# Running maxima on 32 partitions and an output bias as a matmul in a latent attention stage

### What does this kernel compute?

```python
ln = layernorm(latents, ln_l_g, ln_l_b)
q = ln @ Wq.T
kv = concatenate([xn @ Wkv.T, ln @ Wlkv.T], axis=1)
...
attn = einsum('bhid,bhjd->bhij', rmsnorm(q) * SCALE, rmsnorm(k))
attn = where(full_mask, attn, -finfo.max)
attn = softmax(attn, axis=-1)
out = einsum('bhij,bhjd->bhid', attn, v)
...
return out @ Wo.T + bo        # x = x + this
```

### Which lines change?

The buffer of maxima shrinks from 128 to 32 columns, so that its transpose has 32 partitions; the diagonal form and the shift matmul use those 32 partitions, with an all-ones block of 32 rows as weights. The output bias is no longer added on GpSimd: a matmul of a one-row buffer of ones with the bias row opens the accumulation of the output projection. The step `bo` and its semaphore go; the addition to `x` waits for the normed copy instead.

```diff
--- before.py
+++ after.py
@@ -219,7 +219,7 @@
         "PE": "T+0 m+0 K+2 w-1 y-2 f+0 L^-9 Z^-11 R^-10 P+5 C^10 o-1 s+2 X^9",
         "ACT": "cp+4 ln^10 hc^8 ax^8 zn^-11 cn^11 sq+4 hx^8 kh+2 e+0 rp^-17 zk^-11 v+5 oc-1 EX^-10 ac^10",
         "DVE": "mx^13 zs^-8 sp+0 d+2 M+1 n-1 a-2 u+3 ss+4 kl+2 zm^-5 PL^-10 R1^-9 GG^-11 mc^13",
-        "POOL": "lc^6 lx^5 ql+0 iv+2 rs^11 sc-20 zr^-7 bo^8",
+        "POOL": "lc^6 lx^5 ql+0 iv+2 rs^11 sc-20 zr^-7",
     },
 }
 
@@ -1523,11 +1523,11 @@
     TR, PL, PC, KT, S, T, O, M = ps
     cr, cols = sb["const_r"], sb["cols"]
     ident, ident_r = sb["ident"][:, :], cr[:, C_ID:C_ID + P]
-    diag = sb["const"][:, 0:HL]
+    diag = sb["const"][0:32, 0:HL]
     c = C_HEAD - N_CONST_R
     head_rows = sb["const"][:, c:c + HL]
     ctx_g, ctx_b, lat_g, lat_b, q_gamma, k_gamma = (cols[:, COL_LATENT + n:COL_LATENT + n + 1] for n in range(6))
-    bo = sb["rows"][:, R_LATENT:R_LATENT + P]
+    bo = sb["rows"][0:1, R_LATENT:R_LATENT + P]
     router_b = sb["rows"][:, R_ROUTER1:R_ROUTER1 + E1]
     PB = 2 * GB
     table = lambda c, n: sb["const"][:, c - N_CONST_R:c - N_CONST_R + n]
@@ -1603,11 +1603,11 @@
         q_heads = buf("q_heads", [P, HL, P])
         q_hi, q_lo, k_hi, k_lo = ([buf(f"{w}{i}", [P, 2 * P], F32R) for i in range(4)]
                                   for w in ("q_hi", "q_lo", "k_hi", "k_lo"))
-        maxes = buf("maxes", [P, P])
-        neg_max = buf("neg_max", [P, HL, P], F32R)
+        maxes = buf("maxes", [P, 32])
+        neg_max = buf("neg_max", [32, HL, P], F32R)
         probs = [buf(f"probs{i}", [P, 2, HL * P]) for i in range(2)]
         recip, heads = buf("recip", [P, HL]), buf("heads", [P, HL, DL])
-        o_t = [buf(f"o_t{i}", [P, P]) for i in range(2)]
+        o_t, one = [buf(f"o_t{i}", [P, P]) for i in range(2)], buf("one", [1, P])
 
         z_stats, z_mean_var = buf("z_stats", [P, GB, 6]), [buf(f"z_mean_var{i}", [P, GB, 2]) for i in range(2)]
         z_var_eps, z_rstd = buf("z_var_eps", [P, GB]), [buf(f"z_rstd{i}", [P, GB]) for i in range(2)]
@@ -1652,7 +1652,7 @@
         filled, var_done, rstd_done, rstd_made = sem("filled"), sem("var_done"), sem("rstd_done"), sem("rstd_made")
         lo_done, inverse_done, q_lo_done, c_normal = (sem("lo_done"), sem("inverse_done"), sem("q_lo_done"),
                                                       sem("c_normal"))
-        ctx_loaded, passed, biased = sem("ctx_loaded"), sem("passed"), sem("biased")
+        ctx_loaded, passed = sem("ctx_loaded"), sem("passed")
 
         z_stats_done, z_mean_done, z_var_done = sem("z_stats_done"), sem("z_mean_done"), sem("z_var_done")
         z_rstd_done, z_shift_done = sem("z_rstd_done"), sem("z_shift_done")
@@ -1662,7 +1662,7 @@
         second_done, labelled, placed = sem("second_done"), sem("labelled"), sem("placed")
         scattered, listed = [sem(f"scattered{i}") for i in range(4)], sem("listed")
         early_step, listed_early = sem("early_step"), sem("listed_early")
-        SETUP, FILLED = 6, 19
+        SETUP, FILLED = 6, 20
         SENT = 16 * 2 * GB
 
         tiles = relu_experts(nc, ctx, tile_sem, sb, ps, t["w_ffn1"], routed, returned, out, listed_early, listed,
@@ -1799,12 +1799,12 @@
             def transpose_max(n):
                 pe.wait_ge(max_done, n + 1)
                 m_free(pe, "m", n)
-                pe.transpose(M[:, 0:P], maxes[:, :], ident).then_inc(max_transposed, 1)
+                pe.transpose(M[0:32, 0:P], maxes[:, :], ident).then_inc(max_transposed, 1)
 
             def shift(n):
                 pe.wait_ge(neg_max_done, n + 1)
                 for i in range(2):
-                    mm = pe.matmul(T[:, i * 2 * P:(i + 1) * 2 * P], cr[:, C_FULL:C_FULL + P],
+                    mm = pe.matmul(T[:, i * 2 * P:(i + 1) * 2 * P], cr[0:32, C_ONES:C_ONES + P],
                                    neg_max[:, :, :].rearrange("p h q -> p (h q)"), start=False, stop=i == 1)
                 mm.then_inc(shifted, 1)
 
@@ -1827,7 +1827,8 @@
             def out_project(n):
                 pe.wait_ge(o_t_done, n + 1)
                 m_free(pe, "y", n)
-                pe.matmul(M[:, 0:P], o_t[n % 2][:, :], wo, start=True, stop=True).then_inc(out_projected, 1)
+                pe.matmul(M[:, 0:P], one[:, :], bo, start=True, stop=False)
+                pe.matmul(M[:, 0:P], o_t[n % 2][:, :], wo, start=False, stop=True).then_inc(out_projected, 1)
 
             pe.wait_ge(setup_steps, SETUP)
             pe.wait_ge(masks_made, 1)
@@ -2034,15 +2035,15 @@
 
             def add_output(n):
                 dve.wait_ge(out_projected, n + 1)
-                dve.wait_ge(biased, n // GB + 1)
+                dve.wait_ge(x_normal, n // GB + 1)
                 dve.tensor_tensor(x_of(n), M[:, 0:P], x_of(n), ALU.add).then_inc(x_added, 1)
 
             def spread_max(n):
                 dve.wait_ge(max_transposed, n + 1)
                 if n > 0:
                     dve.wait_ge(shifted, n)
-                dve.tensor_tensor(neg_max[:, :, :], M[:, 0:P].unsqueeze(1).broadcast_to([P, HL, P]),
-                                  diag.unsqueeze(2).broadcast_to([P, HL, P]), ALU.mult).then_inc(neg_max_done, 1)
+                dve.tensor_tensor(neg_max[:, :, :], M[0:32, 0:P].unsqueeze(1).broadcast_to([32, HL, P]),
+                                  diag.unsqueeze(2).broadcast_to([32, HL, P]), ALU.mult).then_inc(neg_max_done, 1)
 
             def divide(n):
                 dve.wait_ge(weighted, n + 1)
@@ -2306,11 +2307,6 @@
                 pool.wait_ge(rstd_made, G + 1)
                 pool.tensor_tensor(shift_ln[:, :], shift_ln[:, :], rstd[:, :], ALU.mult).then_inc(rstd_done, 1)
 
-            def add_bias(G):
-                pool.wait_ge(x_normal, G + 1)
-                x = X[:, G * GT:(G + 1) * GT].rearrange("p (b d) -> p b d", d=P)
-                pool.tensor_tensor(x, x, bo.unsqueeze(1).broadcast_to([P, GB, P]), ALU.add).then_inc(biased, 1)
-
             def input_lo(name, G):
                 pool.wait_ge(hi_done, rounded["hx" if name == "X" else "hc", G])
                 if G > 1:
@@ -2363,6 +2359,7 @@
             pool.memset(masked[:, :], MASKED).then_inc(filled, 1)
             for x in v:
                 pool.memset(x[:, :, :, DL:DL + 1], 1.0).then_inc(filled, 2)
+            pool.memset(one[:, :], 1.0).then_inc(filled, 1)
             pool.wait_ge(filled, FILLED)
             pool.wait_ge(ready["blank"], 16)
             for step, i in steps("POOL"):
@@ -2370,7 +2367,7 @@
                     input_lo(step[1].upper(), i)
                 else:
                     {"rs": reciprocal_deviations, "iv": invert, "ql": query_lo, "zr": row_deviations,
-                     "sc": scatter, "bo": add_bias}[step](i)
+                     "sc": scatter}[step](i)
             tiles_gpsimd(pool)
 
         @block.sync
```

### What does the profiler show before the change?

One profiled execution on the slowest core, in us unless ns is written; L12 is line 12 of the kernel. 1 busy time (PEld: TensorE's weight loads), 2 busy tenths in 40 slices (PEclk: granted clock), 3 DMA queues, 4 the chain that ended last, 5 costly groups with the idle time before them and its releaser, 6 DMA issues. The chain is left out here.

```text
span 1374.3 us, 34060 instructions
## 1 busy us (share of the span) xinstructions
PE 1162.7 (85%) x12667; PEld 884.9 (64%) x12667; DVE 878.9 (64%) x2024; ACT 675.9 (49%) x1304; POOL 786.4 (57%) x885
## 2 busy tenths in 40 slices
PE   1899999788888886899969999995699887499992
PEld 0577776555555555566646777774588886388882
DVE  3478887569999994766536666664589877322223
ACT  1244554334544532455435455444789754255551
POOL 3677786446555551444346665552878686765452
PEclk9999999779999998799969999998799998599996
DMA  9920000000000000000000000000000000476665
GB/s 345 381 87 2 2 3 2 15 15 16 15 16 21 10 9 2 0 1 1 1 0 2 3 2 3 2 3 11 21 7 13 9 25 32 128 216 205 196 189 187
DMA packets 51570, 75.45 MB, mean 55 GB/s; under 512 B 13118, under 2 KB 31683, under 8 KB 51152
## 3 DMA queue, kind: packets, MB, share of 16 engines
q1 hardware_dynamic: 43344, 60.57, 13.7%
q0 software_dynamic: 4544, 8.47, 1.8%
q10 hardware_dynamic: 3520, 4.23, 0.9%
HBM read 40.37 MB, written 31.70 MB: 52 GB/s over the span
## 5 line engine op out<-in xcount | busy, mean ns | idle before, releaser
L597 DVE TENSOR_REDUCE maxes<-bank 128x8 f32<-128x1024 f32 x192 | 234.5, 1222 | 56.1 <-PE bank L396 54.5
L524 ACT ACTIVATE self_probs<-bank 128x1024 f32<-128x1024 f32 x128 | 129.1, 1022 | 46.0 <-PE bank L428 45.5
L1475 POOL DMA_INDIRECT returned<-relu_y,relu_slots x78 | 76.3, 978 | 67.9 <-DVE relu_y L1451 51.5
L531 ACT ACTIVATE self_neg_max<-bank 128x512 fp32r<-128x512 f32 x64 | 38.2, 596 | 155.5 <-PE bank L442 155.5
L738 POOL TENSOR_TENSOR self_k_hi_m<-self_kq_hi,const 128x512 fp32r<-128x512 f32 x64 | 66.5, 1039 | 80.3 <-ACT self_kq_hi L552 80.3
L1412 ACT ACTIVATE relu_hidden<-bank,cols 128x256 f32<-128x256 f32 x156 | 73.8, 473 | 76.7 <-PE bank L1371 76.7
L1371 PE MATMUL bank<-latent_kq,relu_w_tile 128*128 128x256 f32 x312 | 94.8, 387 | 0.5 <-DVE latent_kq L1445 0.5
L1379 PE MATMUL bank<-relu_hidden,relu_w_tile 128*128 128x256 f32 x312 | 93.1, 381 | 0.0
L607 DVE RECIPROCAL self_recip<-bank 128x128 f32<-128x128 f32 x64 | 61.2, 957 | 31.6 <-PE bank L455 29.3
L603 DVE TENSOR_SCALAR bank<-bank 128x1024 f32<-128x1024 f32 x64 | 78.2, 1224 | 3.3 <-PE bank L416 3.3
L1445 DVE COPY latent_kq<-bank 128x256 f32<-128x256 f32 x39 | 16.6, 425 | 99.5 <-PE bank L1361 97.2
(11 more groups left out here) (393 smaller groups left out, 3486.6 us busy)
## 6 DMA issues: line engine op xcount, KB each, us to landing
relu_w_tile<-in_w_ffn SPq DMA_DIRECT2D x39, 512.0 KB, 3.5
routed<-blank SPq DMA_DIRECT2D x1, 19760.0 KB, 60.8
relu_slots<-routed SPq DMA_DIRECT2D x39, 130.0 KB, 3.1
x_all<-in_x SPq DMA_DIRECT2D x8, 256.0 KB, 8.3
x_before<-x_all SPq DMA_DIRECT2D x8, 256.0 KB, 2.3
relu_back<-returned SPq DMA_DIRECT2D x4, 512.0 KB, 7.9
latent_mask_rows<-returned ACTq DMA_DIRECT2D x4, 512.0 KB, 8.5
self_ctx_in<-in_ctx SPq DMA_DIRECT2D x8, 192.0 KB, 2.5
```

Source lines behind the costliest of these rows:

```text
L524: act.activation(probs[n % 2][:, 2 * pair:2 * pair + 2, :, :].rearrange("p u j q -> p (u j q)"), T[:, 2 * pair * GT:(2 * pair + 2) * GT], ...
L597: dve.tensor_reduce(out.rearrange("p j u -> p u j"), S.rearrange("p (u j k) -> p u j k", u=2, j=U), AX.X, ALU.max, negate=True).then_inc(m ...
L1475: pool.indirect_dma_start(returned[:, :], bass.IndirectOffsetOnAxis(ap=slots[t % NX][:, b, P:P + 1].bitcast(I32), axis=0), y[t % NY][:, b, ...
```

### What were the times without the change?

| | before |
|---|---|
| device time, median of 3 | 1376.07 us (1369.67 to 1376.5) |
| profiled execution, own time | 1376.07 us |
| its span | 1374.3 us |
| PE busy | 1162.7 us (85%) |
| DVE busy | 878.9 us (64%) |
| ACT busy | 675.9 us (49%) |
| POOL busy | 786.4 us (57%) |
| mean granted TensorE clock | 0.93 of full |

### What happened to the run time?

Change in run time: +1.0%.

The change made the kernel slower: 1387.38 us median (1377.01 to 1399.76, 20 runs) against 1372.55 us (1364.83 to 1384.58, 20 runs), ratio 1.0104 with a 95% interval of [1.0081, 1.0127], so about 14 us. The ratio leaves out one slow run of the kernel after, 1399.76 us.

A forecast was written before the change was run, and what follows sets the result against it. The prediction took no single engine to bound the latent stage, with waits mostly over VectorE and GpSimd. It summed -5 us (GpSimd), +3 us (bias matmuls) and 0 (maxima) to -2 us, from 1376.1 to 1374 us, range 1365 to 1381 us.

The forecast's parts named there:

- What bounds the stage: Latent stage, about 960 to 1165 us: no single engine bounds it; the waits go mostly over VectorE and GpSimd.
- The added matmuls: Latent stage: 32 one-row bias matmuls on TensorE, at most 6.1 us, about half felt: +3 us.
- at most 32 x 0.19 = 6.1 us: Latent stage: upper limit of TensorE time for the bias matmuls, each priced like an output projection pair.
- The 32-partition maxima counted as 0: Latent stage: spread and shift keep their 256 columns, the transpose streams 128, so the 32-partition forms save nearly nothing: 0.
- The saving on GpSimd, -5 us: Latent stage: eight bias additions removed from GpSimd, 10.3 us in all, about half felt: -5 us.
- the 3 us of cost: Latent stage: the part of the bias matmuls' 6.1 us on TensorE counted as felt, about half.
- The way to the other side: Latent stage: TensorE the true limit, all 6.1 us paid, GpSimd's time slack: 1382 us; slower by over 0.5% given 0.13.

### Why was the prediction wrong?

The main cause: TensorE had to switch between matmuls of few rows and matmuls of 128 rows four times in each batch, at about 0.18 us each, and its free time in the stage did not cover that. The part of its order around the output projection (values, bias, projection, shift, first matmul of the next projection) grew from 1.54 to 2.48 us by the medians from start to start over the batches, 0.94 us x 32 = 30 us of TensorE's time, of which 0.71 us x 32 = 23 us are the four switches and 0.23 us x 32 = 7 us the added matmuls. With the whole change kept and only the rows of its bias and shift matmuls raised to 128 (the extra rows zeros or shares of the same sum), the kernel took 1373.6 us, 1.0001 [0.9972, 1.003] of the time before, against 1.0104 [1.0081, 1.0127] with few rows.

**What bounds the stage: half right.** The prediction said that no single engine bounds it and that TensorE had 8.7 us without a matmul in 80. That was so before. It did not carry the thought on: from the first to the last exponential of the stage, 162.6 us, TensorE was without a matmul for 17.5 us, and that is the slack that can hide its new work. After the change 4.1 us were left, and TensorE's lines made up over 80% of the chain of waits. The whole times show no measurable loss while the added demand stayed about within the slack, with intervals of 0.3% either way: ratios of 0.9996 and 1.0001 with 7 us (the bias alone, or the whole change, with 128 rows), 1.0012 with 12 us (the maxima alone on 32 partitions) and 1.0023 with 18 us (the one-row bias alone). At 30 us the loss is clear (1.0104). One run stands off this line: with the one-row bias moved behind the projection the demand was 19 us, and the ratio 1.0071 [1.0039, 1.0103].

**The added matmuls: their own price nearly right, their neighbours missed.** The prediction priced the bias pair at 0.19 us by the projection pair before it, 6.1 us in all. With 128 rows it measured 0.23 us, 7 us in all. With one row it cost 0.55 us, because the values ahead of it, and then the bias pair and the projection, could no longer follow each other at once. The step that failed is the term of the sum "at most 32 x 0.19 = 6.1 us": it took the bias for a matmul like its neighbours. The row count stood in the diff. The latent stage of the kernel before had no such switch to read a price from, but its earlier stages did. In its self-attention stage an output projection of the same size stands ahead of a 32-row matmul:

```profile
81.22 0.39 PE L468 MATMUL bank<-w_out,self_o_t 128*128 128x128 f32 x2
81.53 0.50 PE L428 MATMUL bank<-self_neg_max,const_r 32*128 32x512 f32 x2
```

There the pair takes 0.31 us from start to start, where the one in the latent stage took 0.19. In the gated experts a 16-row matmul stands among matmuls of 128 rows and as many columns:

```profile
602.94 0.40 PE L888 MATMUL bank<-ffn_x_lo,ffn_w_hi 128*128 128x512 f32 x1
603.18 0.40 PE L889 MATMUL bank<-ffn_x_hi,ffn_w_lo 128*128 128x512 f32 x1
603.51 0.49 PE L918 MATMUL bank<-ffn_g_parts,const_r 16*128 16x512 f32 x1
603.93 0.70 PE L928 MATMUL bank<-ffn_hidden,raw_ffn 128*128 128x512 f32 x1
```

The matmul ahead of it takes 0.33 us instead of 0.24, and it takes 0.42 us itself. The two switches thus add 0.27 us (0.09 + 0.18), an estimate from these lines that leaves out what the matmul behind may pay. Four switches in each of 32 batches come to 17 us by it (2 x 0.27 x 32), and with the 6.1 us to 23 us. That is more than the 17.5 us in which TensorE had no matmul, so the loss could have been seen coming in the trace before.

**The 32-partition maxima counted as 0: wrong on the shift.** The prediction argued that columns set the time of the transpose and of the shift. For the recorded length of a matmul that holds: the shift's records have a mean of 338 ns before and 333 ns after for 256 columns. But with the maxima alone on 32 partitions, the projection went from 0.20 to 0.37 us, the shift from 0.32 to 0.43 and the next matmul from 0.18 to 0.28: 0.38 us for each batch, 12 us of TensorE's time where 0 was counted. It fitted into the slack by itself (1374.6 us, ratio 1.0012 [0.9981, 1.0043]), and no longer together with the bias. The transpose was rightly counted as nothing.

The Trainium skill, "TensorEngine Tiling (Array Packing)", section "Key Properties", states: "Changing tiling mode (not just tile) drains the TensorE". If the one-row and the 32-row matmuls share a mode, and those of 128 rows have another, the rule asks for a drain at each change between them. The traces agree with that reading: 0.16 to 0.19 us for such a change, and no price seen between 1 and 32 rows. They show the cost and that it goes with the rows, and not what the engine does meanwhile. The Trainium skill, "TensorE: Matmul & The Clock Gate", section "Why this matters for your kernels", says that a single matmul of 32 rows takes as long as one of 128. The recorded 333 against 338 ns agree; from start to start the shift took 0.43 us instead of 0.32, and its neighbours grew too.

**The saving on GpSimd, -5 us: not there.** The prediction read one addition on the chain of waits, GpSimd packed around it, and counted half of 10.3 us. Of the eight additions that one is the only one on the chain of the whole execution. With the bias left out on both engines the kernel took 1376.7 us, ratio 1.0013 [0.9987, 1.0038]; the low end of that interval allows 1.8 us of saving (0.0013 x 1374.6). One piece of 1.29 us on a chain of 672 pieces (1040 to 1175 us) does not carry a saving of 5 us, and is no sign that even its own length is freed.

**The forecast without the switches.** With 128 rows in all of its matmuls the change took 1373.6 us, next to the 1374 us of the forecast. That is in part luck: neither the 5 us of saving nor the 3 us of cost in the sum could be seen in a whole time.

**The way to the other side was named, and too small.** The prediction did say that TensorE might turn out the true limit and all its new work be paid, at 1382 us. That had the right mechanism with 6.1 us of work. The measured 1387 us comes with 30 us of work by the medians, which is somewhat high: not every batch has the same matmul behind its shift, and in some batches TensorE waited there before, so that part of the price was hidden. The two traces show directly how much was added: in the stretch TensorE was covered by matmuls for 145.1 us before (162.6 - 17.5) and 168.7 us after (172.8 - 4.1), 23.6 us more. The slack took 13.4 us of that (17.5 - 4.1), and the other 10.2 us are the growth of the stretch. The forecast of 1374 us and the range up to 1381 us rested on the small price.

What stays open: of the 14 us, 10.2 lie between the first and the last exponential in the two traces. The other 4 are not placed, as the stages ahead, which the change does not touch, differ by more than that from trace to trace (the first exponential starts at 980.0 us in the kernel after and at 989.8 us in the kernel before). Swapping the bias behind the projection, which halves the number of switches, brought that stretch down to 165.3 us but the whole time only to 1.0071 [1.0039, 1.0103]. With 128 rows in all matmuls the stretch was as long, 165.4 us, at a whole time of 1.0001; so the stretch of a single trace does not order kernels that lie a few us apart. The whole time is shown to hang on the rows; a strict count by switches is shown in TensorE's timeline only.

### What carries over to other kernels?

Before giving a matmul fewer rows, look at its neighbours in TensorE's order: where they have 128 rows, a one-row or 32-row matmul saves nothing itself and costs two switches, here 0.16 to 0.19 us each; filling it up to 128 rows with zeros or with shares of the sum left no loss that could be measured (1.0001 [0.9972, 1.003]), and no gain over the kernel before either. Price a new matmul by distances from start to start, not by durations, at a place of the trace, in whatever stage, where the rows change in the same way. Then set the sum of all such additions against the time that TensorE has free in that stage: two additions that each fit can overrun it together. Where work shows up on the chain of waits in single short pieces only, try the kernel with it left out before its saving is counted.

### What did the runs show of the hardware?

The price of a switch is spread over the matmuls around it: with the 32-row shift alone, the projection in front of it took 0.37 instead of 0.20 us from start to start, the shift 0.43 instead of 0.32 and the matmul behind it 0.28 instead of 0.18. The weight loads differ with it. The kernel before, weight loads (PEld) and matmuls around the shift:

```profile
1099.19 0.30 PEld L1807 LDWEIGHTS bank<-latent_neg_max,const_r 128*128 128x128 f32 x2
1099.42 0.19 PEld L1714 LDWEIGHTS bank<-latent_w_hi,latent_x_hi 128*128 128x128 f32 x1
...
1099.22 0.48 PE L1807 MATMUL bank<-latent_neg_max,const_r 128*128 128x256 f32 x2
1099.54 0.34 PE L1714 MATMUL bank<-latent_w_hi,latent_x_hi 128*128 128x384 f32 x1
```

and the kernel after, around the same matmuls of another batch:

```profile
1031.07 0.29 PEld L1807 LDWEIGHTS bank<-latent_neg_max,const_r 32*128 32x128 f32 x2
1031.49 0.19 PEld L1714 LDWEIGHTS bank<-latent_w_hi,latent_x_hi 128*128 128x128 f32 x1
...
1031.07 0.50 PE L1807 MATMUL bank<-latent_neg_max,const_r 32*128 32x256 f32 x2
1031.49 0.44 PE L1714 MATMUL bank<-latent_w_hi,latent_x_hi 128*128 128x384 f32 x1
```

Before, the load of the next weights starts 0.12 us ahead of its matmul (1099.42 and 1099.54), while the shift still runs. After, load and matmul are put at the same moment (1031.49 and 1031.49), so the load is not hidden across the change of rows. By medians over the batches, the load starts 0.002 us ahead of its matmul at each of the four changes of rows in the kernel after. At the same four places the whole change with 128 rows in its matmuls has 0.03 to 0.12 us. Where the one-row bias stands directly ahead of the 32-row shift, the lead stays at 0.03 us. The lost leads add up to an estimated 0.30 us of the 0.71 us that four switches cost in a batch (0.056 + 0.109 + 0.028 + 0.115, less four times 0.002). So they go with the switch, and are not shown to be its whole price.

Not every odd shape pays. The 96-row matmuls of the projection follow those of 128 rows at 0.11 to 0.12 us before and after, and a transpose whose weights have 32 columns but 128 rows follows its neighbours as before:

```profile
1059.92 0.28 PE L1716 MATMUL bank<-latent_q_hi,latent_k_lo 128*128 128x256 f32 x1
1060.03 0.27 PE L1802 MATMUL bank<-ident,latent_maxes 128*32 128x128 f32 x1
1060.14 0.49 PE L1774 MATMUL bank<-ident,latent_unit 128*128 128x128 f32 x3
```

0.11 us on either side, as for the transpose with 128 columns before (medians of 0.12 and 0.11 us). And 32 contracted rows against 1 showed no price: the one-row bias directly ahead of the 32-row shift took 0.24 us from start to start.
